# Prologue of a decoder-layer kernel rearranged, and identity transposes put where TensorE idles

## The chip, the cores and the metric

One core of a Trainium2 chip runs the whole kernel. The metric is the device time of one execution in microseconds. A core has five engines with instruction queues of their own: PE (TensorE, matrix products into PSUM), DVE (VectorE), ACT (ScalarE), POOL (GpSimd) and SP, which here only issues transfers. They meet through semaphores: an instruction waits until a counter has reached a value, and raises another one when it is done. Each queue runs strictly in the order in which its program is written.

## What is computed

One decoder layer over four batches (B = 4) of 512 rows by 256 columns, in float32. Cut to what matters:

```python
# 1. attention, 16 heads of depth 16, on squared distances
qh, kh, vh = heads(x @ Wq), heads(x @ Wk), heads(x @ Wv)
dist = maximum(q_norm - 2.0 * qk + k_norm, 0.0)      # 512 x 512 per head
scores = where(strictly upper triangle, exp(-gamma * 0.25 * dist), 0.0)
x1 = layernorm(x + (scores @ vh) @ Wo)
# 2. "cross attention": the context's Gram matrix, lower triangle, applied to x1
x2 = layernorm(x1 + x1 + (tril(ctx @ ctx.T) @ x1))
# 3. linear layer, input and weight rounded to an fp8 grid with one scale per tensor
out = layernorm(x2 + fake_fp8(x2) @ fake_fp8(weight).T + bias)
```

The scale of the third step needs the largest |x2| of all four batches, so that step runs once, after the last batch.

## The kernel before

**The work of a batch.** PE transposes x (line 399). ACT and DVE split it into a high and a low part, and PE makes k and q from them by `project` (L414), four units u = 0 to 3: k and q of the first eight heads, then of the other eight. ACT copies each unit out (`piece_1`, L725 and L727) and squares it (L731), DVE takes the rest (`rests`, L930). SP writes these pieces to DRAM and reads them back (`load`, L311) as two stacked operands, `k_stack` and `q_stack`, with 48 rows of pieces and 4 more for norms per half. Two of the four are norms (`norms`, L426, and `norms_back`, L330), the other two are ones. With them one product gives the whole exponent.

**The eight steps of the scores.** `distances(b, p)` (L484) makes two heads' exponents, `exps` on ACT (L755, L759) their exponentials, `clamp` on DVE (L947) one head's clipping, and `mask` on POOL (L1252, L1255) its triangle. `attend(b, g)` (L519) multiplies four heads by v (`values`, L447). There is one PSUM buffer for exponents, so `distances` of step p + 1 waits for all `exps` of step p. The first eight heads are steps 0 to 3.

**The rest of a batch.** `project_out` (L533) and a layer norm give x1, whose inverse root POOL takes with `pow` (L1270). `ctx_transposed` (L464) and `context_gram` (L477) make the Gram matrix, `attend_context` (L550) applies it, a second norm follows, and `x2_transposed` (L559) transposes.

**How it is staged.** A prologue loads the weights, projects batch 0, and then runs batch 0's scores, its Gram matrix and batch 1's projections. Then `period(n)` for n = 1, 2 mixes the scores of batch n with the second half of batch n - 1 and the projections of batch n + 1; period 3 has no projections, period 4 no scores. The end quantises x2, adds the residual by a scaled identity (L687), multiplies by the weight (L696) and normalises (L1194 to L1214, L897). In every queue the order is written out by hand.

**The ones.** POOL fills `ones`, two rows of `y`, and SP copies it by four transfers into the ones rows of both stacks; PE waits for `ones_in` before `distances(0, 0)`.

**Transposes of the identity.** `warmed` (L615) is on PE only at the start: 26 transposes of the identity into an unused PSUM bank before x arrives, and 8 after.

## Time and profile before

| what | us |
|---|---|
| time, median of 3 runs | 273.66 (273.14 to 273.92) |
| the profiled execution's own time | 272.52 |
| its span, first to last instruction | 270.7 |
| PE busy | 207.6 (77%) |
| DVE busy | 161.2 (60%) |
| ACT busy | 138.4 (51%) |
| POOL busy | 98.4 (36%) |
| mean granted clock of PE | 0.893 |

The profile is of one execution. The span is 1.8 us shorter than that execution's time, and its time 1.1 us below the median. "Busy" is the time in which an engine executes; a granted clock of 1.00 is 2.4 GHz and 0.50 is 1.2 GHz. The chain of waits is followed back from the last instruction, at each step to what released it; what stands in it set the end in this execution.

### The profile page before, as it was taken

Reading aid. Unit: us, or ns where it says so; the run is one execution under the profiler, and the core shown is the slowest. Engines: PE = TensorE matmul, PEld = TensorE weight load, DVE = VectorE, ACT = ScalarE, POOL = GpSimd, SP = SyncE. Lnnn points to the kernel's source line nnn. Section 1 sums busy time; section 2 is a strip of 40 time slices with the busy share of each in tenths; the row PEclk is TensorE's granted clock in tenths of the full one; section 3 lists DMA queues with packets and bytes.
Section 4 is the critical chain, followed back from the end, with each engine's and each line's share of the span. In section 5 each row is a group of like instructions: output and inputs, shape, how many; then the busy total and the mean of one; then the engine's idle time right before and its main releaser. Section 6 shows DMA issues by size and latency. Waiting matters only on the chain.

```text
span 270.7 us, 4059 instructions
## 1 busy us (share of the span) xinstructions
PE 207.6 (77%) x1385; PEld 134.8 (50%) x1385; DVE 161.2 (60%) x335; ACT 138.4 (51%) x225; POOL 98.4 (36%) x182
## 2 busy tenths in 40 slices
PE   7868496786699959779999977999688858379220
PEld 7617264551267545535866653586364446235110
DVE  1745626645127585583389858249968163776992
ACT  3743459765257725544877754577753300060245
POOL 4000333532432274354445535535776420500322
PEclk9988869996789968999999999999999997759755
DMA  4965995599596149729903895970000000000035
GB/s 162 339 201 139 252 241 104 189 223 296 122 160 143 61 173 189 229 73 193 199 13 116 217 181 212 190 133 7 0 0 2 0 0 0 0 2 0 0 117 194
DMA packets 17674, 34.33 MB, mean 127 GB/s; under 512 B 1784, under 2 KB 9336, under 8 KB 16312
## 3 DMA queue, kind: packets, MB, share of 16 engines
q1 hardware_dynamic: 16536, 32.98, 49.0%
q10 hardware_dynamic: 1120, 1.11, 1.3%
q8 instruction: 11, 0.18, 0.3%
q14 instruction: 7, 0.06, 0.1%
HBM read 18.75 MB, written 15.20 MB: 125 GB/s over the span
## 4 chain that ended last, share of the span: by engine, by line
PE 56%; DVE 15%; ACT 9%; issue 8%; DMA 7%; POOL 2%; SPq 1%; ACTq 0%; POOLq 0%; DVEq 0%
PE o_ps L519 12%; PE m_ps L550 7%; PE m_ps L477 7%; PE m_ps L533 5%; PE m_ps L414 5%; PE m_ps L447 4%; PE z_ps L484 4%; ACT e_sb L755 3%; DMA piece_dram<-piece 3%; PE s_ps L484 3%; DMA q_stack<-piece_dram 3%; PE s_ps L687 2%; DVE y L1194 2%; PE m_ps L559 2%; DVE e_sb L947 2%
## 5 line engine op out<-in xcount | busy, mean ns | idle before, releaser
L947 DVE TENSOR_SCALAR e_sb<-e_sb,clamp_hi,clamp_lo 128x1280 f32<-128x1280 f32 x64 | 59.8, 964 | 43.3 <-ACT e_sb L759 43.3
L755 ACT ACTIVATE e_sb<-s_ps 128x1024 f32<-128x1024 f32 x64 | 62.9, 1034 | 29.9 <-PE s_ps L484 29.9
L1252 POOL TENSOR_SCALAR_AFFINE_SELECT e_sb<-e_sb 128x384 f32<-128x384 f32 x64 | 45.4, 709 | 77.2 <-DVE e_sb L947 77.2
L519 PE MATMUL o_ps<-e_sb,v_sb 128*32 128x128 f32 (+3 forms) x512 | 42.2, 474 | 4.5 <-ACT oT L765 2.8
L519 PEld LDWEIGHTS o_ps<-e_sb,v_sb 128*32 128x32 f32 x512 | 16.6, 117 | 30.3 <-issue 24.6
L484 PE MATMUL z_ps<-q_stack,k_stack 52*128 52x256 f32 x64 | 23.5, 367 | 10.2 <-ACT e_sb L759 3.6
L484 PE MATMUL s_ps<-q_stack,k_stack 52*128 52x512 f32 (+2 forms) x192 | 28.2, 344 | 0.0
L550 PE MATMUL m_ps<-x,gram 128*128 128x256 f32 x80 | 22.0, 427 | 7.3 <-DVE x L1002 3.3
L1270 POOL TENSOR_TENSOR rstd<-var_eps,neg_half 128x2 f32<-128x2 f32 x16 | 12.5, 855 | 31.6 <-DVE var_eps L974 24.5
L477 PE MATMUL m_ps<-cT 128*128 128x512 f32 (+3 forms) x64 | 20.7, 481 | 2.8 <-DVE cT L953 2.8
L1255 POOL TENSOR_SCALAR_AFFINE_SELECT e_sb<-e_sb 128x128 f32<-128x128 f32 x64 | 22.5, 352 | 0.0
L484 PEld LDWEIGHTS z_ps<-q_stack,k_stack 52*128 52x128 f32 x64 | 12.2, 191 | 20.2 <-issue 9.5
L550 PEld LDWEIGHTS m_ps<-x,gram 128*128 128x128 f32 x80 | 16.1, 210 | 11.8 <-issue 7.8
L484 PEld LDWEIGHTS s_ps<-q_stack,k_stack 52*128 52x128 f32 x192 | 21.4, 193 | 0.0
L759 ACT ACTIVATE e_sb<-z_ps 128x512 f32<-128x512 f32 x32 | 19.8, 619 | 0.0
L477 PEld LDWEIGHTS m_ps<-cT 128*128 128x128 f32 x64 | 11.9, 215 | 10.3 <-issue 8.3
L777 ACT ACTIVATE gram<-m_ps 128x512 f32<-128x512 f32 (+1 forms) x12 | 6.3, 528 | 19.1 <-PE m_ps L477 19.1
L533 PE MATMUL m_ps<-wo_sb,oT 128*128 128x256 f32 x64 | 15.3, 385 | 0.8 <-ACT oT L765 0.8
L1002 DVE TENSOR_SCALAR x<-y,mean_var,rstd 128x256 f32<-128x256 f32 x32 | 12.6, 450 | 4.2 <-POOL rstd L1270 4.1
L1329 POOL TENSOR_TENSOR row_rstd<-row_var,neg_half 128x2 f32<-128x2 f32 x8 | 5.6, 705 | 24.2 <-DVE row_var L1207 24.2
L792 ACT ACTIVATE x2T<-m_ps 128x512 f32 (+1 forms) x4 | 2.4, 597 | 21.9 <-PE m_ps L559 21.9
L533 PEld LDWEIGHTS m_ps<-wo_sb,oT 128*128 128x128 f32 x64 | 11.6, 190 | 2.7 <-issue 1.0
(154 smaller groups left out, 347.0 us busy)
## 6 DMA issues: line engine op xcount, KB each, us to landing
piece_dram<-piece SPq DMA_DIRECT2D x16, 512.0 KB, 3.7
k_stack<-piece_dram SPq DMA_DIRECT2D x14, 384.0 KB, 6.0
q_stack<-piece_dram SPq DMA_DIRECT2D x14, 384.0 KB, 8.4
piece_dram<-piece SPq DMA_DIRECT2D x16, 256.0 KB, 5.2
x2b<-in_x SPq DMA_DIRECT2D x4, 512.0 KB, 11.4
c_in<-in_ctx SPq DMA_DIRECT2D x4, 512.0 KB, 12.5
out_x<-x2b SPq DMA_DIRECT2D x8, 256.0 KB, 2.1
k_stack<-piece_dram SPq DMA_DIRECT2D x2, 288.0 KB, 4.7
```

The costliest lines, as they stand in the source:

```text
L414: last = mm(bank[:, 0:S], w[:, k, c * P:(c + 1) * P], a[:, k, :], start=(n == 0), stop=(n == 3 * C - 1))
L477: last = mm(m_ps[i % 2][:, at:at + w], cT[:, k, j * P:(j + 1) * P], cT[:, k, j * P:S], start=(k == 0), stop=(k == C - 1))
L484: return mm(dst, k_stack[rows, n, j * P:(j + 1) * P], q_stack[rows, n, 0:w], start=True, stop=True)
L519: last = mm(o_ps[32 * q:32 * q + 32, 0:w], v_sb[:, j, head(n), :], e_sb[:, slot, KEY_AT[j]:KEY_AT[j] + w], start=(g % 2 == 0 and j == 3), ...
L533: last = mm(m_ps[p][:, (t % 2) * E:(t % 2 + 1) * E], oT[:, c, t * P:(t + 1) * P], wo_sb[:, c, :], start=(c == 0), stop=(c == C - 1))
L550: last = mm(m_ps[0][:, (t % 2) * E:(t % 2 + 1) * E], gram[:, at:at + P], x1[:, j, :], start=(j == 0), stop=(j == t))
L755: act_fn(e_sb[:, slot:slot + 2, i * S:(i + 1) * S], s_ps[i][:].rearrange("p (h s) -> p h s", h=2), ACT.Exp).then_inc(exp_done, 1)
L759: act_fn(e_sb[:, slot:slot + 2, 2 * S:PACK], z_ps[:].rearrange("p (h s) -> p h s", h=2), ACT.Exp).then_inc(exp_done, 1)
L947: nc.vector.tensor_scalar(e, e, clamp_hi[:, head(h):head(h) + 1], clamp_lo[:, head(h):head(h) + 1], ALU.min, ALU.max).then_inc(clamped, 1)
L1002: nc.vector.tensor_scalar(dst[:, t, :], y[:, t, :], mean_var[:, t, 0:1], rstd[:, t:t + 1], ALU.subtract, ALU.mult).then_inc(normed, 1)
L1252: g.affine_select(out=blocks, in_=blocks, compare_op=ALU.is_gt, fill=0.0, base=0, pattern=[[0, 3], [-1, P]], channel_multiplier=1)
L1255: g.affine_select(out=block0, in_=block0, compare_op=ALU.is_gt, fill=0.0, base=0, pattern=[[-1, P]], channel_multiplier=1).then_inc(masked, 1)
```

## The change

1. **Ones.** The buffer `ones` and SP's four transfers go. DVE fills all of `q_stack` with 1.0 as its first instruction, POOL all of `k_stack` in place of `ones`; the loads of unit 0 wait for both (`ones_set` 2).
2. **SP in batch 0.** `norms_back(0, 0)` moves behind the loads of the other heads of units 0 and 1.
3. **Batch 0's order.** The weights' transposes and `values(0)` run before the second `norms_first`; batch 1's transposes and projections move up between `distances(0, 0)` and `(0, 3)`; batch 0's Gram matrix moves down to steps 5 to 7. ACT and DVE follow; on DVE `weight_largest` moves up and `quantise_weight` down to step 5.
4. **POOL.** Two small instructions, a product and a `pow` on constants, come before the first mask.
5. **Periods 1 to 3.** `attend_context(n - 1, 1)` is split around the last projection, `attend(n, 2)` around the second context transpose; ACT's `heads_out(n, 0)` moves from between the parts of step 7 to behind step 5; some DVE steps change places by one or two.
6. **Transposes of the identity** (`idled`) on PE: 24 and 30 in period 4, 4 and 8 at the end, into a free PSUM bank.

```diff
@@ SP
-            sp.wait_ge(ones_set, 1)
-            for z in range(2):
-                for stack, row in ((q_stack, NORM + 2), (k_stack, NORM)):
-                    sp.dma_start(stack[HALF * z + row:HALF * z + row + 2].bitcast(F32),
-                                 ones.rearrange("p (a s) -> p a s", a=1).to_broadcast([2, H // 2, S])).then_inc(ones_in, 16)
...
+                if u == 0:
+                    sp.wait_ge(ones_set, 2)
...
-            norms_back(0, 0, 32)
             load(0, 0, True, slice(1, QUAD))
             load(0, 1, True, slice(1, QUAD))
+            norms_back(0, 0, 32)
@@ PE, period
+            def idled(times):
+                for _ in range(times):
+                    tr(s_ps[1][:, 0:P], ident[:], ident[:])
...
+                if not scores:
+                    idled(24)
                 attend_context(n - 1, 0, prep)
...
-                attend_context(n - 1, 1)
+                attend_context(n - 1, 1, False, (2,))
                 if prep:
                     project(n + 1, 3, m_ps[1])
+                attend_context(n - 1, 1, False, (3,))
...
                     ctx_transposed(n, 0, prep)
-                    attend(n, 2)
+                    attend(n, 2, (3, 2))
                     ctx_transposed(n, 1, prep)
+                    attend(n, 2, (1, 0))
...
+                else:
+                    idled(30)
                 x2_transposed(n - 1, 0, scores)
@@ PE, batch 0
+            distances(0, 0, True)
+            project(1, 0, m_ps[0])
+            distances(0, 1, True)
+            project(1, 1, m_ps[1])
+            distances(0, 2, True)
+            attend(0, 0)
+            project(1, 2, m_ps[1])
+            distances(0, 3, True)
+            project(1, 3, m_ps[1])
+            distances(0, 4, True)
+            norms(1)
+            attend(0, 1)
+            distances(0, 5, True)
             ctx_transposed(0, 0, True, True)
             ctx_transposed(0, 1, True, True)
+            distances(0, 6, True)
             context_gram(0, 0)
             context_gram(0, 1)
+            distances(0, 7, True)
             context_gram(0, 2)
...
             attend(0, 2)
@@ PE, end
+            idled(4)
             pe.wait_ge(amax_column, 1)
...
+            idled(8)
             pe.wait_ge(ident_scaled, 1)
@@ ACT, period
                     exps(n, 5)
+                    heads_out(n, 0)
...
-                    heads_out(n, 0)
                     exps(n, 7, (1, 2))
@@ DVE
+            nc.vector.memset(q_stack[:].bitcast(F32), 1.0).then_inc(ones_set, 1)
@@ POOL
-            g.memset(ones, 1.0).then_inc(ones_set, 1)
+            g.memset(k_stack[:].bitcast(F32), 1.0).then_inc(ones_set, 1)
...
+            pool.wait_ge(exp_free, 2)
+            g.tensor_tensor(row_var[:, 0:2], neg_half[:, 0:2], neg_half[:, 0:2], ALU.mult).then_inc(const_step, 1)
+            pool.wait_ge(const_step, 2)
+            g.tensor_tensor(row_rstd[:, 0:2], row_var[:, 0:2], neg_half[:, 0:2], ALU.pow)
```

On ACT, in batch 0, the program before has from the first exponentials on (e_sb are the exponentials, gram the Gram matrix, xT_high batch 1's x, piece and square its projections):

```order
L755 ACTIVATE e_sb<-s_ps 128x2x512 x2
L759 ACTIVATE e_sb<-z_ps 128x2x256
L777 ACTIVATE gram<-m_ps 128x512
L755 ACTIVATE e_sb<-s_ps 128x2x512 x2
L759 ACTIVATE e_sb<-z_ps 128x2x256
L777 ACTIVATE gram<-m_ps 128x512
L777 ACTIVATE gram<-m_ps 128x256
L755 ACTIVATE e_sb<-s_ps 128x2x512 x2
L759 ACTIVATE e_sb<-z_ps 128x2x256
L708 ACTIVATE xT_high<-m_ps 128x512 x2
```

The changed program has at the same place:

```order
L718 ACTIVATE xT_high<-m_ps 128x512 x2
L765 ACTIVATE e_sb<-s_ps 128x2x512 x2
L769 ACTIVATE e_sb<-z_ps 128x2x256
L737 ACTIVATE piece<-m_ps 128x512
L741 ACTIVATE square<-m_ps 128x512
L765 ACTIVATE e_sb<-s_ps 128x2x512 x2
L769 ACTIVATE e_sb<-z_ps 128x2x256
L735 ACTIVATE piece<-m_ps,q_scale 128x512
L741 ACTIVATE square<-m_ps 128x512
```

Batch 1's projections now stand where the Gram matrix stood, and its x ahead of the exponentials.

On PE, from the second half of the last batch to the end, the program before has:

```order
L533 MATMUL m_ps<-wo_sb,oT 128x256 x8
L550 MATMUL m_ps<-x,gram 128x256 x10
L559 MATMUL m_ps<-ident,x 128x128 x8
L677 MATMUL o_ps<-ident,fin 1x128
L679 MATMUL z_ps<-square 128x1
L687 MATMUL s_ps<-x2b,square 128x512 x4
```

The changed program has there (all four groups of identity transposes are line 563):

```order
L531 MATMUL m_ps<-wo_sb,oT 128x256 x8
L563 MATMUL s_ps<-ident 128x128 x24
L548 MATMUL m_ps<-x,gram 128x256 x10
L563 MATMUL s_ps<-ident 128x128 x30
L558 MATMUL m_ps<-ident,x 128x128 x8
L563 MATMUL s_ps<-ident 128x128 x4
L686 MATMUL o_ps<-ident,fin 1x128
L688 MATMUL z_ps<-square 128x1
L563 MATMUL s_ps<-ident 128x128 x8
L697 MATMUL s_ps<-x2b,square 128x512 x4
```

Nothing else on PE changed places there.

On POOL, the changed program has ahead of the first mask (row_var and row_rstd are used here for the two small instructions alone; the trace before names the ISA row of its line 1270 MODIFY_POOL_CONFIG):

```order
L1311 ISA
L1311 ISA fin<-amax 128x1
L1313 ISA
L1313 TENSOR_TENSOR row_var<-neg_half 128x2
L1315 TENSOR_TENSOR row_rstd<-row_var,neg_half 128x2
L1258 AFFINE_SELECT e_sb<-e_sb 128x3x128
```

In the program before, that third ISA row stood in period 1, ahead of the first inverse roots:

```order
L1255 AFFINE_SELECT e_sb<-e_sb 128x128
L1270 ISA
L1270 TENSOR_TENSOR rstd<-var_eps,neg_half 128x2 x2
L1252 AFFINE_SELECT e_sb<-e_sb 128x3x128
```

It moved from the periods to the prologue, and there is one such row in either program.

## Rows read from the trace of the kernel before

**Rows 1.** Chain of waits, whole span: start us, us, what runs.

```profile
14.05 8.09 DMA piece_dram<-piece
...
25.48 7.38 DMA q_stack<-piece_dram
...
65.51 4.38 PE o_ps L519 x32
...
77.21 1.63 PE m_ps L447 x12
...
97.66 2.90 PE m_ps L550 x6
...
130.02 1.62 PE m_ps L447 x12
...
147.31 1.38 PE m_ps L550 x6
...
154.18 3.28 PE m_ps L550 x14
...
163.23 1.03 ACT e_sb L755
...
167.41 4.57 PE m_ps L477 x16
...
176.65 1.62 PE m_ps L447 x12
```

**Rows 2.** Busy time by stretch: us, busy per engine, PEclk, DMA share, GB/s.

```profile
19.00:20.00 1.00, 1.00 (x4) 0.00 (x0) 0.17 (x1) 0.00 (x0) 0.00 (x0) 0.50 0.20 66
20.00:21.00 1.00, 1.00 (x7) 0.83 (x5) 0.09 (x1) 0.59 (x1) 0.00 (x0) 0.50 0.13 51
```

**Rows 3.** DMA issues of the ones rows: count, KB each.

```profile
q_stack<-y SPq DMA_DIRECT2D x2, 32.0 KB
```

**Rows 4.** Timeline of POOL in period 1: start, us, instruction, [idle before].

```profile
93.36 1.54 POOL L1270 TENSOR_TENSOR rstd<-var_eps,neg_half 128x2 f32<-128x2 f32 x2 [7.03 <-issue]
```

**Rows 5.** The instructions of line 1270: duration ns, first and last start.

```profile
L1270 POOLq MODIFY_POOL_CONFIG  x2: 12/12/12, 86.4 to 86.4; - x2
```

**Rows 6.** Timeline of ACT, DVE and POOL in batch 0.

```profile
36.42 1.80 DVE L947 TENSOR_SCALAR e_sb<-e_sb,clamp_hi,clamp_lo 128x1280 f32<-128x1280 f32 x2 [4.62 <-ACT e_sb L759]
...
39.28 0.29 POOL L1255 TENSOR_SCALAR_AFFINE_SELECT e_sb<-e_sb 128x128 f32<-128x128 f32 x1
...
48.98 1.94 ACT L755 ACTIVATE e_sb<-s_ps 128x1024 f32<-128x1024 f32 x2 [1.81 <-PE s_ps L484]
...
51.29 0.70 ACT L725 ACTIVATE piece<-m_ps,q_scale 128x512 fp32r<-128x512 f32 x1
```

**Rows 7.** Timeline at the start: a POOL memset of 2048 columns.

```profile
2.19 1.80 POOL L1302 MEMSET v_sb<- 128x2048 f32 x1
```

**Rows 8.** Timeline at the start: the identity transposes on PE.

```profile
1.83 4.47 PE L615 MATMUL o_ps<-ident 128*128 128x128 f32 x26 [1.83 <-POOL ident L1299]
```

**Rows 9.** Busy time by stretch at the start, columns as in rows 2.

```profile
2.00:3.00 1.00, 1.00 (x6) 1.00 (x7) 0.33 (x2) 0.09 (x1) 1.00 (x2) 1.00 0.52 180
...
5.00:6.00 1.00, 1.00 (x11) 1.00 (x10) 0.00 (x0) 0.85 (x1) 0.00 (x0) 1.00 0.14 36
```

**Rows 10.** Timeline of the end, after the last batch's scores.

```profile
223.26 2.90 PE L550 MATMUL m_ps<-x,gram 128*128 128x256 f32 x6 [3.31 <-DVE x L1002]
...
234.42 1.97 PE L559 MATMUL m_ps<-ident,x 128*128 128x128 f32 x8 [4.19 <-DVE x L1002]
...
237.36 0.58 PE L679 MATMUL z_ps<-square 1*128 1x1 f32 x2 [0.75 <-DVE square L1175]
...
239.15 5.95 PE L687 MATMUL s_ps<-x2b,square 128*128 128x512 f32 x8 [1.21 <-DVE square L1182]
...
248.37 1.91 PE L696 MATMUL s_ps<-wqT,e_sb 128*128 128x256 bf16 x16
...
249.01 1.42 DVE L1194 BATCH_NORM_STATS2 y<-s_ps 128x6 f32<-128x256 f32 x4 [2.09 <-PE s_ps L696]
```

More of the change, by code:

```diff
@@ L454, in ctx_transposed @@
                 pe.wait_ge(c_in_ld, 16 * (n + 1))
-                if first:
-                    pe.wait_ge(v_act, c + 1)
+                if first and c == 0:
+                    pe.wait_ge(squared, 5)
+                    pe.wait_ge(rest_dve, 5)
+                elif first:
+                    pe.wait_ge(norm_rest, 2)
                 elif c == 0:
@@ L535, in project_out, with attend_context @@
                 last.then_inc(wo_mm, 1)
-            def attend_context(b, p, prep=False):
+            def attend_context(b, p, prep=False, rows=None):
                 if p == 0:
@@ L545, in attend_context @@
                     pe.wait_ge(rest_dve, 4 * b + 9)
-                for t in (2 * p, 2 * p + 1):
+                for t in rows or (2 * p, 2 * p + 1):
                     pe.wait_ge(normed, 8 * b + t + 1)
@@ L551, in attend_context @@
                                   start=(j == 0), stop=(j == t))
-                last.then_inc(xat_mm, 1)
+                if t % 2:
+                    last.then_inc(xat_mm, 1)
             def x2_transposed(b, c, scores):
@@ L1023, in period @@
                 ln_sums(n - 1, 0, 1)
-                if scores:
-                    clamp(n, 4)
                 if prep:
@@ L1029, in period @@
                 if scores:
-                    clamp(n, 5)
+                    clamp(n, 4)
                 ln_out(n - 1, 0, 0)
@@ L1033, in period @@
                 if scores:
-                    clamp(n, 6)
+                    clamp(n, 5)
                 if prep:
```

101 lines of the change are left out of this document (40 added, 61 removed).

## The prediction

> **What bounds the kernel now.** I read the chain of waits first, since it names what set the end. It is not one engine: PE holds 56% of it, and between PE's pieces stand DMA, ACT, DVE and "issue". Four places in it have something to give. First the wait for batch 0's stacks: a store that began at 14.05 is on the chain for 8.09 us, and the load of q_stack that ends it for 7.38, so step 1 of the scores starts at 32.9 [rows 1]. Then period 1: from its first `values` at 77.21 to the next period's at 130.02 are 52.81 us, while period 2 takes 176.65 - 130.02 = 46.63 [rows 1]. The programs of the two are the same, so 6.18 us of period 1 are no work. Third, the Gram matrix at the end of each period waits for ACT and DVE (ACT's part of step 7 at 163.23, the matmuls at 167.41 [rows 1]). Fourth the end, where PE works at the lower clock: the residual's matmuls L687 run from 239.15 until the weight's matmuls follow at 248.37, and DVE waits 2.09 us for these [rows 10]. I sum against the profiled execution (272.52 us, 1.1 below the median of 273.66) and take the gains off the median.
>
> **Period 1: 6.2 us.** POOL had nothing left to do after 86.3 and began the first inverse root at 93.36, after 7.03 us for which the profile has no releaser [rows 4]; a MODIFY_POOL_CONFIG of that line stands at 86.4 [rows 5]. The later instructions of the line show no such gap. So I read the 7 us as a preparation that is needed once, before the first `pow`. In its wake x1 came late and PE idled, and the first `attend_context` ran at half clock, 2.90 us against 1.38 for the same six matmuls a period later [rows 1]. The change puts two small instructions of this kind into the prologue, where POOL has a hole of some 20 us between the weights' maximum and the first mask; there 7 us cost nothing (its cover would be gone only if the first mask came before about 20 us; it comes after 33). Period 1 then takes what period 2 takes: 52.81 - 46.63 = 6.2 us. If the preparation had to be repeated after masks, the gain would be 0, but then periods 2 and 3 would show it now.
>
> **Periods 1 to 3: 4.2 us.** In periods 1 and 2 the last projection moves ahead of 8 of the 14 matmuls of L550, which take 8/14 of 3.28 = 1.9 us [rows 1]. Step 7's distances (0.7 us) now lie between projection and norms, so the norms end some 1.2 us earlier. ACT's copy of the heads (0.6 us, as any copy of 512 columns from PSUM) is no longer between the parts of step 7, but behind step 5, where ACT would wait for PE anyway. Together 1.8 us, all of it in front of DVE's last clamps and so of the Gram matrix: 3.7 us for two periods. What is late next there is DVE, which has about a microsecond left before those clamps. Period 3 has no projection; it gets the 0.6 us of the copy, of which I take 0.5. The small exchanges on DVE lie beside a PE that works without a gap: 0.
>
> **The start and the stacks.** The ones cost SP four issues and 4 x 32 KB [rows 3] of transfers that touch two partitions each. From 18 to 21 us only 0.13 to 0.20 of the 16 DMA engines are busy, that is two or three, at 51 to 66 GB/s [rows 2], while everyone waits for the pieces. I take it that the ones sit on the same two or three; 128 KB at 57 GB/s are 2.3 us. The bounds are 0 (another cause) and 2.6. Moving `norms_back` behind the loads brings the last load 1.2 us forward (four issues), but the norms now land behind 1.2 MB, so `distances(0, 0)`, which ran at 26.6 in the shadow of the load, starts when everything is there: 32.9 - 2.3 - 1.2 + about 1 = 30.4 us. In their place are two memsets of 4096 columns. POOL's costs twice the 1.80 us of 2048 columns [rows 7], 3.6 us, in front of work that has time until 18. DVE's has no row: at the 0.73 ns per column of a clamp (0.94 us for 1280) it is 3.0 us, at the rate of DVE's statistics (1.42 us for 4 x 256 [rows 10]) 5.7. I take 3.6, the nearest kind of instruction; DVE's first needed result is at 6.4 us, so it is free, and costs 0.7 at the far end.
>
> POOL's masks take 1.1 us in place of 0.5 where DVE clamps beside them (a pair is done 3.2 us after its exponentials, 36.4 to 39.57 [rows 6]). If the memset held POOL up in the same way, the identity, and with it the first transposes, would come up to 4.7 us late. The Trainium skill ("SBUF — State Buffer", Who interferes with whom) says that a DVE instruction with at most one SBUF input outside the 2-port modes does not contend with GpSimd; by that rule it costs nothing here. No row shows a large memset on DVE, so this stays open.
>
> **Batch 0: 0, between +5 and -10.** From d0 = 30.4 on I follow the new order by rows: distances to exponentials 0.7 us, exponentials 2.35, a piece and its square 1.05 (48.98, 51.29 and 52.3 [rows 6]), masks 3.2 after the exponentials, `attend` 2.35, a projection 1.65. Step 1's exponentials end 7.3 us after d0. Then: masks 3.2, attend(0, 0) 2.35, projection 1.65, piece 1.05, exponentials 3 2.35, masks of heads 4 to 7 and the norms 3.6, attend(0, 1) 2.35, distances and exponentials 5 3.1, two clamps and the context's copy 2.6, two thirds of the Gram matrix 3.4 (of 4.57 [rows 1]), step 7 3.1, masks 3.2, attend(0, 3) 2.35: values(1) at 72 us, against 77.2. That is with the high clock. At the low clock `attend` takes 4.38 [rows 1], each of three 2.0 more, the Gram matrix 3.4, projection and norms 1.8, the distances and attend(0, 2) 3.3 more: 87 us. PE is idle for over 2 us three times on this path (before attend(0, 0), the norms and the Gram matrix), and such gaps precede the low clock in this trace; on the other hand the work after each is long. I take about one low stretch per gap, 5 us: 77, no gain. So the earlier projections give nothing by themselves; what they shorten at the turn to period 1 is used up by gaps within batch 0.
>
> **The end: 4.3 us.** The 24 transposes fill the 3.31 us before `attend_context` [rows 10], the 30 the 4.19 us before x2's transposes [rows 10]. At the start 6 such transposes were counted from 2 to 3 us and 11 from 5 to 6 [rows 9], 0.2 and 0.1 us each, and nothing but transposes had run on PE [rows 8]: they brought the clock up. At 0.1 us each they take some 2.5 and 3 us and end before the work comes. Then the six matmuls take 1.5 in place of 2.90: 1.4 us. The x2 transposes take about 1.0 for 1.97, of which DVE's maximum beside them lets 0.5 through; L679 0.3 for 0.58. Of the sixteen records of L687 the first eight take 5.95 us, the last eight, from about 245 on, 3.4, or 0.43 each [rows 10]; sixteen at that price are 6.9 for 9.2 us: 2.3. DVE then goes on when its own work is done, at 246.1 instead of 249.01 [rows 10]. 1.4 + 2.9 = 4.3. The groups of 4 and 8 stand where PE waits for DVE.
>
> The Trainium skill ("TensorE: Matmul & The Clock Gate", Part 4: PE-mode transpose) speaks against this: transposes do not count as PE being busy, the high clock does not engage. The trace disagrees in the count above. By the skill this term would turn to the loss of the first rival.
>
> **Sum.** 6.2 + 3.7 + 0.5 + 0 + 4.3 = 14.7 us; 273.66 - 14.7 = **259.0 us**.
>
> **Rivals.**
> - *The transposes don't hold the clock.* At 0.2 us each they last 4.8, 6.0, 0.8 and 1.6 us, beyond the gaps by 1.5, 1.8, 0.8 and 0.4: 4.3 us of gain become 4.5 of loss, 267.8 us. Against it is the count at the start. Chance 0.08.
> - *Batch 0 keeps the high clock:* 254 us. Its gaps are hardly longer than those that had no such effect at 40 to 60 us. Chance 0.15.
> - *Batch 0 worse than taken* (the ones were not the cause of the late store, or more low stretches): 261.5 to 266 us. Chance 0.11.
> - *The first inverse root still waits,* because the preparation is undone by the masks: 265.2 us. Chance 0.05.
> - *DVE's memset holds up POOL:* 263.7 us. Chance 0.03.
> - *Slower.* One mechanism: PE's clock. The new order leaves PE waiting for masks in batch 0; if it is at 1.2 GHz from `distances(0, 0)` to `attend(0, 3)`, that costs 10 us against my sum, and if transposes don't raise it, 8.8 more: 277.8 us. It is slower than before from 14.7 us of such loss on. For it speaks 0.50 in the stretches from 19 to 21 us [rows 2]; against it that long work has always brought the clock back. Chance 0.03.
>
> **Numbers.** Forecast 259.0 (256.5 to 261.5) with 0.55. The range 253.5 to 265.5 takes in the forecast, the high clock, most of the worse batch 0, the inverse root and the memset. Three thousandths is about what this measurement can tell from no change: faster by more 0.96, within it 0.01, slower 0.03.
>
> **What would show it.** POOL's first inverse root follows DVE's variance within 0.2 us, and period 1 is as long as period 2 to a microsecond. The two stores' tail before 20 us is shorter by 2 us, and the first distances start at 29 to 32. Values(1) starts at 75 to 79 us. The Gram matrix of period 2 begins some 35.5 us after that period's values (37.4 before). From 219 us of the old count on the granted clock stays 1.00 until the weight's matmuls, and L687 takes 6.9 us. I am wrong if batch 0 takes another length by over 3 us, or if PE falls to 0.50 behind the identity transposes.

## Result and the profile after

The changed kernel takes **258.34 us** (median of 6 runs, 256.54 to 258.93) against 273.79 us (6 runs, 271.67 to 274.94) of the kernel before on the same chip: a ratio of 0.944, 95% interval 0.940 to 0.948. 259.0 us were predicted, 253.5 to 265.5 the range. The profiled execution is a short one of 256.54 us with a span of 254.8 us; the span of before was 270.7 us.

The chain of waits after the change answers to [rows 1] (start us, us, what runs; the line numbers are about two lower on TensorE: L519 is now L517, L550 is L548, L477 is L475, L447 is L442):

```profile
14.10 2.75 DMA piece_dram<-piece
...
21.52 6.23 DMA q_stack<-norm_dram
...
39.11 4.00 PE o_ps L517 x32
...
60.14 5.09 PE m_ps L475 x12
...
73.84 1.62 PE m_ps L442 x12
...
98.58 1.54 PE m_ps L548 x6
...
143.79 1.55 PE m_ps L548 x6
...
155.02 4.57 PE m_ps L475 x16
...
164.27 1.61 PE m_ps L442 x12
...
182.16 4.06 PE o_ps L517 x32
...
205.08 3.71 PE m_ps L531 x16
```

To be read there: the tail of the second store fell from 8.09 to 2.75 us; the first `values` of period 1 start at 73.84 and no more at 77.21; L548's six matmuls take the same 1.55 us in period 1 and in period 2 (before, 2.90 and 1.53, of which 1.38 are on the chain). Other work now stands at half clock: `attend` at 39.11 and 182.16 (4.0 us in place of 2.36) and the first Gram matmuls (60.14). Before, it was `attend` at 65.51 (4.38 us) and the Gram matmuls at 34.38.

`values(2, 0)` follows at 119.0 us (TensorE's timeline), so I can cut both spans at the same instructions and compare stage by stage. All numbers are us; "period" is from `values` to the next period's `values`, period 3 to the output projection's sixteen matmuls (205.08; 216.26 before), "end" from there to the end of the span. The first line is before, the second after, the rest are the experiments of the next section, so that one can look back to it. Each line is one profiled execution:

```
kernel               values(1)  period 1  period 2  period 3   end    span
before                 77.2      52.8      46.6      39.6     54.4   270.7
after                  73.8      45.2      45.2      40.8     49.7   254.8
a1_no_idle             74.9      45.3      45.3      40.8     55.5   261.8
a2_no_prime            76.2      51.0      45.2      39.1     50.0   261.6
b1_prime               78.2      46.7      46.7      41.3     55.2   268.1
b2_ones                75.0      53.4      46.7      39.6     54.5   269.2
c1_order0_back         73.8      45.3      45.2      39.1     49.8   253.2
c2_periods_back        75.6      46.7      46.7      39.6     49.7   258.2
v1_norms_first         70.5      45.2      45.2      39.1     49.7   249.7
v2_warm                71.0      45.2      45.2      39.1     49.7   250.2
v3_both                70.2      45.2      45.2      39.1     49.8   249.5
d1_warm_p3             75.6      45.2      45.2      39.1     49.7   254.9
d2_only24              76.0      45.2      45.3      39.1     52.3   257.9
v4_two                 69.8      45.3      45.2      39.1     49.7   249.1
```

Of the 15.9 us between the two spans, 3.4 lie in batch 0, 7.6 in period 1, 1.4 in period 2, 4.7 in the end, and period 3 gives 1.2 back.

**POOL.** The timeline of POOL in the prologue after the change:

```profile
13.39 0.38 POOL L1311 PARTITION_ALL_REDUCE fin<-amax  x1 [6.36 <-issue]
20.91 0.19 POOL L1313 TENSOR_TENSOR row_var<-neg_half 128x2 f32<-128x2 f32 x1 [7.14 <-issue]
21.18 0.74 POOL L1315 TENSOR_TENSOR row_rstd<-row_var,neg_half 128x2 f32<-128x2 f32 x1
```

And in period 1, where [rows 4] had the 7.03 us:

```profile
84.57 1.35 POOL L1276 TENSOR_TENSOR rstd<-var_eps,neg_half 128x2 f32<-128x2 f32 x2 [1.61 <-DVE var_eps L983]
```

The preparation is there again, 7.14 us without a releaser, but in front of the new instruction at 20.91, where nothing waits for POOL. The first inverse root of period 1 now follows DVE's variance. `partition_all_reduce` has a gap without a releaser ahead of it too, 6.36 us; before, a longer wait for the weights' maximum stood there, in which such a gap wouldn't show.

**The memsets.** The timeline of DVE at the start:

```profile
1.71 3.47 DVE L1086 MEMSET q_stack<- 128x4096 f32 x1 [1.71 <-PEq L1351]
```

And that of POOL:

```profile
1.48 0.29 POOL L1305 TENSOR_SCALAR_AFFINE_SELECT ident<-ident 128x128 f32<-128x128 f32 x1 [0.49 <-POOL ident L1303]
1.73 3.51 POOL L1307 MEMSET k_stack<- 128x4096 f32 x1
5.18 1.81 POOL L1308 MEMSET v_sb<- 128x2048 f32 x1
```

DVE's takes 3.47 us (3.6 taken), POOL's 3.51 beside it, and the 2048 columns of v_sb 1.81 as before [rows 7]. So POOL keeps its rate beside DVE (3.51 us is twice 1.80), and the identity, finished at 1.77, isn't late: the rival that the memset would cost 4.7 us is out. That agrees with the Trainium skill ("SBUF — State Buffer", Who interferes with whom). What DVE's memset takes without POOL's beside it no run shows.

**The end.** TensorE's timeline, which answers to [rows 10]:

```profile
208.61 2.78 PE L563 MATMUL s_ps<-ident 128*128 128x128 f32 x24
212.08 1.53 PE L548 MATMUL m_ps<-x,gram 128*128 128x256 f32 x6 [0.69 <-DVE x L1011]
...
217.53 3.44 PE L563 MATMUL s_ps<-ident 128*128 128x128 f32 x30
221.88 1.09 PE L558 MATMUL m_ps<-ident,x 128*128 128x128 f32 x8 [0.91 <-DVE x L1011]
...
224.10 0.38 PE L688 MATMUL z_ps<-square 1*128 1x1 f32 x2 [0.49 <-DVE square L1181]
...
225.69 3.70 PE L697 MATMUL s_ps<-x2b,square 128*128 128x512 f32 x8 [0.19 <-DVE square L1188]
```

The 24 transposes take 2.78 us and the 30 take 3.44, 0.115 us each, and end 0.7 and 0.9 us before the work comes. The six matmuls take 1.53 us (2.90 before), the transposes of x2 1.09 (1.97), L688 0.38 (0.58), and the first eight residual matmuls 3.70 (5.95). The rows of busy time show the granted clock at 1.00 from 186 us on; its first smaller value stands at 236 to 238:

```profile
222.00:224.00 2.00, 1.62 (x13) 1.25 (x13) 2.00 (x5) 0.60 (x1) 2.00 (x1) 1.00 0.00 0
...
236.00:238.00 2.00, 0.00 (x0) 0.00 (x0) 1.93 (x4) 0.00 (x0) 0.10 (x1) 0.76 0.00 0
```

### The profile page after: what moved, and what is told of

Same layout as the page of the kernel before. It is cut to its first block, busy times and chain, and to the rows that moved or that the text cites. A ratio compares the mean times of both kernels' runs of the same rounds, so it can differ in the third digit from the quotient of the medians.

```text
span 254.8 us, 4195 instructions
## 1 busy us (share of the span) xinstructions
PE 204.7 (80%) x1451; PEld 136.5 (54%) x1451; DVE 162.6 (64%) x335; ACT 138.6 (54%) x225; POOL 105.1 (41%) x184
## 4 chain that ended last, share of the span: by engine, by line
PE 43%; DVE 20%; DMA 11%; ACT 8%; issue 6%; POOL 6%; SPq 4%; POOLq 0%; ACTq 0%; DVEq 0%
PE o_ps L517 10%; PE m_ps L409 6%; PE m_ps L548 6%; PE m_ps L475 6%; DMA x2b<-in_x 5%; PE m_ps L531 4%; DVE e_sb L956 3%; POOL e_sb L1258 3%; PE m_ps L442 3%; ACT e_sb L765 3%; DMA q_stack<-norm_dram 2%; PE z_ps L482 2%; DVE e_sb L1082 2%; DVE y L1200 2%; PE s_ps L482 2%
## 5 line engine op out<-in xcount | busy, mean ns | idle before, releaser
L956 DVE TENSOR_SCALAR e_sb<-e_sb,clamp_hi,clamp_lo 128x1280 f32<-128x1280 f32 x64 | 58.8, 957 | 46.0 <-ACT e_sb L769 45.9
L1258 POOL TENSOR_SCALAR_AFFINE_SELECT e_sb<-e_sb 128x384 f32<-128x384 f32 x64 | 49.6, 776 | 74.9 <-DVE e_sb L956 74.9
L517 PE MATMUL o_ps<-e_sb,v_sb 128*32 128x128 f32 (+3 forms) x512 | 41.7, 465 | 6.2 <-POOL e_sb L1261 6.2
L517 PEld LDWEIGHTS o_ps<-e_sb,v_sb 128*32 128x32 f32 x512 | 15.7, 115 | 29.6 <-issue 18.8
L482 PE MATMUL s_ps<-q_stack,k_stack 52*128 52x512 f32 (+2 forms) x192 | 27.6, 338 | 0.0
L475 PE MATMUL m_ps<-cT 128*128 128x512 f32 (+3 forms) x64 | 19.9, 463 | 4.8 <-DVE cT L962 4.8
L1261 POOL TENSOR_SCALAR_AFFINE_SELECT e_sb<-e_sb 128x128 f32<-128x128 f32 x64 | 21.5, 336 | 0.0
L548 PE MATMUL m_ps<-x,gram 128*128 128x256 f32 x80 | 19.6, 388 | 1.5 <-DVE y L969 0.8
L475 PEld LDWEIGHTS m_ps<-cT 128*128 128x128 f32 x64 | 11.2, 199 | 12.8 <-issue 10.3
L548 PEld LDWEIGHTS m_ps<-x,gram 128*128 128x128 f32 x80 | 14.5, 189 | 4.8 <-issue 1.4
```

Source lines behind the costliest of these rows:

```text
L475: last = mm(m_ps[i % 2][:, at:at + w], cT[:, k, j * P:(j + 1) * P], cT[:, k, j * P:S], start=(k == 0), stop=(k == C - 1))
L482: return mm(dst, k_stack[rows, n, j * P:(j + 1) * P], q_stack[rows, n, 0:w], start=True, stop=True)
L517: last = mm(o_ps[32 * q:32 * q + 32, 0:w], v_sb[:, j, head(n), :], e_sb[:, slot, KEY_AT[j]:KEY_AT[j] + w], start=(g % 2 == 0 and j == 3), ...
L548: last = mm(m_ps[0][:, (t % 2) * E:(t % 2 + 1) * E], gram[:, at:at + P], x1[:, j, :], start=(j == 0), stop=(j == t))
L956: nc.vector.tensor_scalar(e, e, clamp_hi[:, head(h):head(h) + 1], clamp_lo[:, head(h):head(h) + 1], ALU.min, ALU.max).then_inc(clamped, 1)
L1258: g.affine_select(out=blocks, in_=blocks, compare_op=ALU.is_gt, fill=0.0, base=0, pattern=[[0, 3], [-1, P]], channel_multiplier=1)
```

## Experiments

Each run is compared with the kernel before on its own chip; medians of before were 273.2 to 274.9 us there. The same program shows batch 0 with different lengths: `values(1)` stands at 73.8, 74.9, 75.6, 75.6, 76.0 and 76.2 us in the six profiles whose batch 0 is that of the changed kernel. Its own profile was the earliest of them. So I take single profiles for stages, and medians for sums. A difference of one or two us in batch 0 between two single profiles shows nothing by itself.

**1. The identity transposes taken out** (a1_no_idle).

```diff
-                if not scores:
-                    idled(24)
...
-                else:
-                    idled(30)
...
-            idled(4)
...
-            idled(8)
```

> The changed kernel without the 66 identity transposes of its last batch and end (idled(24), idled(30), idled(4), idled(8) taken out); all else as changed. My theory: they hold TensorE's clock through its waits, and that is worth 4.3 to 4.7 us. Then the time is 258.3 + 4.5 = 262.8 us, the granted clock falls to 0.50 twice behind 205 us, and from L531 of the last batch (205 us) to the end of the span there are 54 us as before the change, not 49.7. Rival one, that transposes don't hold the clock: the same clock and the same time with or without them, 258.3, or up to 4.5 us less where they stand in PE's way (253.8). Rival two, that the end was shortened by the new order of DVE's work in the last batch: 258.3 too, but with the clock falling.

Measured: 263.01 us (261.57 to 264.49), 4.7 more than after the change; the end takes 55.5 us in place of 49.7. TensorE's timeline of the end of this run:

```profile
213.33 1.89 PE L548 MATMUL m_ps<-x,gram 128*128 128x256 f32 x6 [3.31 <-DVE x L1005]
216.01 5.83 PE L548 MATMUL m_ps<-x,gram 128*128 128x256 f32 x14 [0.78 <-DVE y L963]
226.03 1.97 PE L558 MATMUL m_ps<-ident,x 128*128 128x128 f32 x8 [4.19 <-DVE x L1005]
...
230.76 5.71 PE L691 MATMUL s_ps<-x2b,square 128*128 128x512 f32 x8 [1.21 <-DVE square L1182]
```

The rows of busy time of the same run, columns as in [rows 2]:

```profile
216.00:218.00 2.00, 1.99 (x5) 1.64 (x6) 0.74 (x2) 0.00 (x0) 0.00 (x0) 0.50 0.00 0
...
226.00:228.00 2.00, 1.97 (x9) 1.68 (x9) 1.41 (x3) 0.60 (x1) 1.95 (x1) 0.50 0.00 0
```

The clock falls to 0.50 in both places. That is more loss than the 4.3 us that I had put down, since here the fourteen matmuls of L548 also run at half clock (5.83 for 3.29), which they hadn't done before the change; the stage is 5.8 us longer, the median 4.7. What the Trainium skill says ("TensorE: Matmul & The Clock Gate", Part 4: PE-mode transpose), that the high clock doesn't engage for transposes, would have made this run as fast as the changed kernel or faster; the measurement decides against it for these transposes (128x128, f32, of the identity).

**2. Only the first 24 kept** (d2_only24).

```diff
-                else:
-                    idled(30)
...
-            idled(4)
...
-            idled(8)
```

> The changed kernel with only the first 24 of its identity transposes (those ahead of the last attend_context); the 30, the 4 and the 8 are taken out. It splits the prediction's term for the end: 1.4 us for these, 2.9 for the others. By the prediction's split 258.3 + 2.9 = 261.2 us, with the transposes of x2, L679 and the sixteen residual matmuls (9.2 us) at the low clock again. Rival, that once the clock is up it stays up for the rest of the end: 258.3 us.

Measured: 259.28 us (258.06 to 260.87), with an end of 52.3 us, 2.6 longer than with all. L558 takes 1.97 us again and the first eight of the residual's matmuls 5.45. So the split holds in the stages: 2.9 predicted for the later groups, 2.6 found. The median moves by only 0.9, with a ratio of 0.947 (0.939 to 0.955) that overlaps that of the full change, so the time alone would not have told it. In this profile period 3 is 1.7 us shorter than in the changed kernel's (39.1), which experiment 5 takes up; 2.6 less 1.7 are the 0.9.

**3. POOL's two instructions taken out** (a2_no_prime).

```diff
-            pool.wait_ge(exp_free, 2)
-            g.tensor_tensor(row_var[:, 0:2], neg_half[:, 0:2], neg_half[:, 0:2], ALU.mult).then_inc(const_step, 1)
-            pool.wait_ge(const_step, 2)
-            g.tensor_tensor(row_rstd[:, 0:2], row_var[:, 0:2], neg_half[:, 0:2], ALU.pow)
```

> The changed kernel without POOL's two small instructions of the prologue (the product and the pow on two columns). My theory, a preparation that is paid once before the first pow: the first inverse root of period 1 has 7.0 us in front of it without a releaser, period 1 lasts 51.4 us and not 45.2, the time is 258.3 + 6.2 = 264.5 us. Rival, that the wait in period 1 lay under other work and the order of the periods brought its gain: no more than 2 us are lost, 258.3 to 260.3.

Measured: 263.10 us (261.49 to 263.41). The wait is back in POOL's timeline, and period 1 lasts 51.0 us:

```profile
92.84 1.54 POOL L1276 TENSOR_TENSOR rstd<-var_eps,neg_half 128x2 f32<-128x2 f32 x2 [7.49 <-issue]
```

5.8 us are lost in period 1, but only 4.8 in the median. Period 3 is 1.7 us shorter here (39.1): its `attend` of heads 4 to 7 runs at the high clock (2.36 us), which gives that much back in this profile. Experiment 5 takes that up.

**4. The two instructions alone** (b1_prime): the same four lines added to the kernel before.

> The kernel before the change with only POOL's two small instructions added in the prologue. My theory: period 1 takes what period 2 takes, 46.6 us in place of 52.8, and 273.8 - 6.2 = 267.6 us. Rival, that the gain is there only together with the new order, since another wait (DVE's clamps, the Gram matrix) ends last without it: 270 to 273.8 us.

Measured: 269.15 us (268.27 to 270.08), ratio 0.983 (0.975 to 0.990). Period 1 takes 46.7 us as period 2 does, exactly as expected, 6.1 us less than before; and again period 3 is longer, 41.3 in place of 39.6, with `attend` at 4.05 us. The gain of 6.2 was right where it was computed; 1.7 of it are lost two periods later. Nor was the place in the prologue free in the old order. POOL's timeline there:

```profile
35.23 0.18 POOL L1307 TENSOR_TENSOR row_var<-neg_half 128x2 f32<-128x2 f32 x1 [10.90 <-issue]
```

The gap is 10.90 us here and not 7, and the first mask stands at 36.20, where it stood at 31.02 before; batch 0 is a microsecond longer in this profile (78.2). In the changed order the maximum of the weights, and with it the gap, comes 8 to 10 us earlier, and the two instructions are done by 24.4 us in every profile.

**5. Twelve identity transposes ahead of that `attend`** (d1_warm_p3).

```diff
                 if scores:
                     distances(n, 5)
+                    if not prep:
+                        for _ in range(12):
+                            tr(m_ps[1][:, 0:P], ident[:], ident[:])
                     attend(n, 1)
```

> The changed kernel with 12 identity transposes ahead of attend of heads 4 to 7 in the last period with scores, nothing else. It asks why period 3 became 1.2 us longer and not 0.5 shorter. Theory: TensorE had waited 2.4 of the 5 us before it and the clock had fallen, attend took 4.06 us and not 2.36; with the transposes it takes 2.36 and the time is 258.3 - 1.7 = 256.6 us. Rival, that VectorE's new order made the masks late and the clock is beside the point: 258.3 us.

Measured: 257.22 us (254.81 to 259.29), ratio 0.938 (0.931 to 0.946): 1.1 us below, which the time alone can't tell from no change. The stage can: period 3 takes 39.1 us in place of 40.8. Busy time in the stretch before and at `attend` (columns as in [rows 2]), after the change:

```profile
180.00:182.00 2.00, 0.50 (x7) 0.29 (x3) 1.97 (x5) 1.77 (x2) 2.00 (x5) 1.00 0.00 0
182.00:184.00 2.00, 1.84 (x12) 0.59 (x16) 2.00 (x3) 0.66 (x2) 1.25 (x3) 0.60 0.00 0
```

And in a2_no_prime:

```profile
188.00:190.00 2.00, 0.70 (x8) 0.50 (x6) 1.97 (x4) 1.56 (x2) 2.00 (x5) 1.00 0.00 0
190.00:192.00 2.00, 1.64 (x20) 0.66 (x24) 2.00 (x4) 0.86 (x2) 1.25 (x3) 1.00 0.00 0
```

And in c1_order0_back (experiment 8), whose period 3 is the same program too:

```profile
180.00:182.00 2.00, 0.55 (x8) 0.35 (x4) 1.97 (x5) 1.71 (x2) 2.00 (x5) 1.00 0.00 0
182.00:184.00 2.00, 1.80 (x24) 0.73 (x28) 2.00 (x3) 0.72 (x2) 1.25 (x2) 1.00 0.00 0
```

In all three TensorE waits for the masks: 0.50, 0.70 and 0.55 us busy of 2. In the first the clock then drops to 0.60, in the others it stays at 1.00. The program is the same there, and the wait is as long. Nor is it the moment, counted from the start of the span: `attend` starts at 182.16 after the change and takes 4.06 us, at 182.20 in c1_order0_back and takes 2.36. Of the ten profiles in which this wait is not filled, three have the low clock there (after, a1_no_idle, b1_prime) and seven the high one. So what decides it stays open.

That the twelve transposes are what kept the clock up in this run is therefore not shown by it alone, since most profiles without them kept it too; all four with such transposes (this one, v2_warm, v3_both, v4_two) have the high clock. The account of period 3 doesn't need it: the new order saves 0.5 us (39.6 in the three kernels with the old order and the high clock, 39.1 in those with the new), and where the clock falls it takes 1.7.

**6. The order inside the periods put back** (c2_periods_back).

```diff
-            def attend_context(b, p, prep=False, rows=None):
+            def attend_context(b, p, prep=False):
...
-                    attend(n, 2, (3, 2))
+                    attend(n, 2)
...
                     exps(n, 5)
-                    heads_out(n, 0)
```

(and VectorE's sequence in `period` as before the change)

> The changed kernel with the order inside the periods as it was, on TensorE (attend_context whole, attend(n, 2) whole), ScalarE (heads_out between the parts of step 7) and VectorE; identity transposes stay. Theory from the traces: periods 1 and 2 take 46.6 us each again and not 45.2, so 258.3 + 2.8 = 261.1 us, less up to 1.7 if attend of period 3 then meets the high clock (259.4). Rival, the prediction's size of 1.85 a period and 0.5 in the third: 262.5 us. Rival, that the order is worth nothing and periods 1 and 2 differ from before only by the start they got: 258.3 us.

Measured: 259.92 us (259.57 to 260.53). Periods 1 and 2 take 46.7 us each, period 3 39.6 with the high clock: 1.45 and 1.45 and 0.5 us. The stages fit the expectation from the traces; its 259.4 us and the measured median are 0.5 apart, the rivals' 262.5 and 258.3 are 2.6 and 1.6 away.

**7. The ones alone** (b2_ones): in the kernel before, the four transfers replaced by the two memsets.

```diff
-            sp.wait_ge(ones_set, 1)
-            for z in range(2):
-                for stack, row in ((q_stack, NORM + 2), (k_stack, NORM)):
-                    sp.dma_start(...)
...
+            nc.vector.memset(q_stack[:].bitcast(F32), 1.0).then_inc(ones_set, 1)
...
-            g.memset(ones, 1.0).then_inc(ones_set, 1)
+            g.memset(k_stack[:].bitcast(F32), 1.0).then_inc(ones_set, 1)
```

> The kernel before the change with only the ones changed: the two stacks are set to one by VectorE and GpSimd, and SP's four transfers of 32 KB go. Theory as in the prediction, 128 KB at the rate of two or three DMA engines: the first load of the stacks is issued 2.3 us earlier than at 20.2 us, at 17.9, and the time is 271.5 us. Theory after the traces: the four transfers stand in front of the packets of the second store on the two engines that they use and hold it up for 5.3 us; then the load is issued at 14.9 us, the first values of period 1 begin 3.4 to 5.3 us earlier than at 77.2, and the time is 268.5 to 270.4 us. Rival, that the store was late for another cause, such as the order of the projections: 273.8 us and the load still at 20.

Measured: 271.66 us against 274.05 of the kernel before on its chip (median of 10 runs; nine lie from 270.83 to 274.52, one at 266.29, and no interval is given for the ratio). The 2.4 us between the medians are thus not clear of noise. SP's timeline, the last part of the second store and the first two loads, in the kernel before:

```profile
14.05 0.33 SPq L297 DMA_DIRECT2D piece_dram<-piece  x1
20.22 0.80 SPq L311 DMA_DIRECT2D k_stack<-piece_dram  x2
22.16 0.77 SPq L311 DMA_DIRECT2D q_stack<-piece_dram  x2
```

And with the ones changed:

```profile
14.89 0.33 SPq L289 DMA_DIRECT2D piece_dram<-piece  x1
15.83 0.81 SPq L305 DMA_DIRECT2D k_stack<-piece_dram  x2
17.66 0.77 SPq L305 DMA_DIRECT2D q_stack<-piece_dram  x2
```

The load of `q_stack` is the one that waits for this store (that of `k_stack` waits for the pair of stores before it). From the store's issue to that load are 8.11 us before and 2.77 now: 5.3 us less, by the ones alone. The store itself moves the same bytes. b1_prime, the only other profile with the four transfers, has 7.32 us there. So the cause of the late store is the one that I had named, and its size at the store is more than twice the 2.3 us. In the time it was the prediction's number that came out (271.5 us) and not that of the theory after the traces (268.5 to 270.4): `values(1)` is only 2.2 us earlier. The stores themselves were issued 0.8 us later in this profile (14.89 for 14.05), and at the end of batch 0 TensorE waits longer ahead of `distances(1, 0)`, 4.12 us without a releaser at 64.98 where it was 2.50 at 69.89. What I can't show is why 128 KB hold up a store for 5.3 us: at the 57 GB/s of [rows 2] they are 2.3, and the trace doesn't list the ones' landing. That stays open.

**8. Batch 0's order put back** (c1_order0_back), which puts `norms_back(0, 0)` ahead of the remaining loads too; memsets, POOL's instructions, periods and transposes stay.

```diff
             load(0, 1, True, slice(0, 1), stack_first)
+            norms_back(0, 0, 32)
             load(0, 0, True, slice(1, QUAD))
             load(0, 1, True, slice(1, QUAD))
-            norms_back(0, 0, 32)
...
+            ctx_transposed(0, 0, True, True)
+            ctx_transposed(0, 1, True, True)
...
             distances(0, 0, True)
-            project(1, 0, m_ps[0])
+            context_gram(0, 0)
```

> The changed kernel with the order of batch 0 as it was (the context's transposes and Gram matrix first, the projections of batch 1 later, norms_back ahead of the remaining loads); memsets, pow in the prologue, periods and identity transposes stay. Theory: of the 3.4 us that batch 0 gained, 2.4 are the ones' (their own run) and 1.0 the order's, so 258.3 + 1.0 = 259.3 us. Rival one, that the order carries all of it, since the ones' gain is used up by the later steps: 261.7 us. Rival two, that the new order costs as much as it brings, as the prediction took it, or more: 257.5 to 258.5 us.

Measured: 255.24 us (254.36 to 257.44), 3.1 us below the changed kernel. None of my three numbers was that. The ratio is 0.937 (0.928 to 0.945), which touches the 0.944 (0.940 to 0.948) of the changed kernel, so all that is clear is that the new order of batch 0, with the norms behind the loads, brings no gain. Period 3 is 1.7 us shorter than in the changed kernel's profile, with `attend` at the high clock, and that is no merit of the old order. The two profiles with the old order and memsets have `values(1)` at 75.0 and 73.8 (mean 74.4), the six with the new order at 75.4 in the mean. The chain of waits shows what the old order had against it:

```profile
59.84 2.36 PE o_ps L514 x32
62.20 5.65 issue
69.32 4.49 PE o_ps L514 x32
```

"issue" is a wait without a releaser in the profile; TensorE goes on with `distances(1, 0)`, for which SP issues batch 1's norms at 64.78 (SP's timeline), and then `attend` runs at half clock. The new order removes this wait (`distances(1, 0)` follows without a gap at 69.34), and is still no earlier. So something else in it costs as much. Two things came in together, the order and the norms behind the loads, and the next run takes them apart.

**9. Only `norms_back` put back** (v1_norms_first): the changed kernel with the one line moved, as in the first lines of the diff above.

> The changed kernel with norms_back(0, 0) put back ahead of the remaining loads, nothing else. Theory: the norms' 64 KB then land by 22 us, distances(0, 0) and the projection behind it run while the loads still come (at 22 us in place of 28.1), distances(0, 1) starts at some 29 us in place of 32.4 and the values of period 1 1 to 2.5 us earlier: 255.8 to 257.3 us. Rival, that norms_back has to wait for its place behind the packets of the first loads and puts the last load off by 1.2 us: 258.3 to 259.5 us.

Measured: **253.14 us** (251.50 to 255.16), ratio 0.929 (0.921 to 0.937), 5.2 below the changed kernel and clear of its interval. Its profile, the shortest of its four runs, is 5.1 us shorter than the changed kernel's: 3.3 in batch 0 (`values(1)` at 70.5 for 73.8) and 1.7 in period 3, where the clock stayed up (39.1 for 40.8). TensorE's timeline at the first distances, after the change:

```profile
28.08 0.55 PE L482 MATMUL z_ps<-q_stack,k_stack 52*128 52x256 f32 x1 [6.80 <-DMA q_stack<-norm_dram]
```

And in this run:

```profile
22.58 0.35 PE L482 MATMUL z_ps<-q_stack,k_stack 52*128 52x256 f32 x1 [0.62 <-DVE n_piece L949]
...
23.75 0.50 PE L409 MATMUL m_ps<-xT_high,wk_high 128*128 128x512 f32 x1 [0.27 <-DVE xT_low L923]
...
29.24 0.39 PE L482 MATMUL z_ps<-q_stack,k_stack 52*128 52x256 f32 x1 [3.83 <-DMA q_stack<-piece_dram]
```

The norms' 64 KB land in time for `distances(0, 0)` at 22.58, with the projection at 23.75 in the shadow of the loads, and the wait for the loads comes after that work (3.83 us at 29.24, where the projection of the changed kernel had just begun). In batch 0 the ones are then worth some 3.3 us (77.7, the mean of the two profiles with the ones' transfers, to 74.4), the new order 3.9 (74.4 to 70.5), and norms behind the loads cost 3.3 against the changed kernel's own profile and 4.9 against the mean of six (70.5 to 75.4). All of it has one or two profiles on a side, and the six alone spread over 2.4 us, so these are good to one or two microseconds.

**10. Waits filled in batch 0 and period 3** (v2_warm): the changed kernel with identity transposes, 60 ahead of `distances(0, 0)`, 18 ahead of `attend(0, 0)`, 18 ahead of the first Gram matmuls, 14 ahead of period 3's `attend`.

> The changed kernel with more identity transposes where TensorE waits and the clock then fell: 60 ahead of distances(0, 0), 18 ahead of attend(0, 0), 18 ahead of batch 0's Gram matrix, 14 ahead of attend of heads 4 to 7 in the last period with scores. Theory: at some 0.1 us each they fit the waits, the clock stays 1.00 from 5 to 237 us, the projection takes 1.6 in place of 2.9, attend(0, 0) 2.36 in place of 4.00, the Gram's twelve matmuls 3.4 in place of 5.1, attend of period 3 2.36 in place of 4.06: up to 6 us on TensorE, 4 of it on the path, 254.3 us. Rival one, that ACT and DVE are late behind these places anyway: 257 to 258.3 us. Rival two, that the transposes run beyond the waits: 259 to 261 us.

Measured: **251.67 us** (250.96 to 252.03), ratio 0.921 (0.914 to 0.928); 6.7 us below the changed kernel, and more than I had expected. The granted clock is 1.00 in every stretch of 2 us from 20 to 76 us; from 23 to 29.7 nothing but transposes runs on TensorE, where the changed kernel, which waits there, falls to 0.50 from 26 us on. That is the plainest sign that they hold the clock. In the profiles 2.8 us of the gain are in batch 0 and 1.7 in period 3. `attend(0, 0)` takes 2.36 us, the twelve Gram matmuls 3.69, `values(1)` stands at 71.0. The 60 took 6.74 us and ended at 29.7, later than the stacks came in the changed kernel (27.75): the count was too high.

**11. Both** (v3_both): `norms_back` first, and 28 behind the first projection, 10, 18 and 12 at the other three places. And **12. both, with only the 18 and the 12** (v4_two).

```diff
             distances(0, 6, True)
+            pe.wait_ge(cT_act, 1)
+            for _ in range(18):
+                tr(m_ps[0][:, 0:P], ident[:], ident[:])
             context_gram(0, 0)
```

> The changed kernel with norms_back(0, 0) back ahead of the remaining loads and identity transposes at four waits, their counts fitted to the waits at the measured 0.115 us each: 28 behind the first projection of batch 1, 10 ahead of attend(0, 0), 18 ahead of batch 0's Gram matrix, 12 ahead of attend of heads 4 to 7 in the last period with scores. Theory, that both gains add where they don't share a place: the run with norms_back alone had values(1) at 70.5 us with the Gram matrix at the low clock for 2.8 us, so values(1) at 67.7 us and 253.1 - 2.8 - 0.5 = 249.8 us. Rival, that both shortened the same wait and batch 0 is then bound by ScalarE's exponentials and the second half's stacks: 251.5 us or more.

> The changed kernel with norms_back(0, 0) back ahead of the remaining loads and identity transposes at two waits alone: 18 ahead of batch 0's Gram matrix and 12 ahead of attend of heads 4 to 7 in the last period with scores. Theory: where four groups gave 251.0 us, the 28 behind the first projection filled a wait whose end they may have put off (they ended at 31.3 us, the loads come at some 29.2), so without them batch 0 is up to 1.5 us shorter, 249.5 to 250.5 us. Rival, that batch 0 now ends with the landing of batch 1's norms in the stacks (TensorE waited 2.1 us for it in the run with four groups) whatever TensorE does before: 251 us. Second rival, that without the 28 the clock falls over the first projections as it did with norms_back alone (0.57 from 30 to 34 us) and costs more than they did: 252 us.

Measured: 251.01 us (250.17 to 254.31; ratio 0.918, 0.910 to 0.926) and **250.86 us** (249.49 to 253.46; ratio 0.912, 0.906 to 0.918). The gains didn't add: `values(1)` is at 70.2 and 69.8, not at 67.7. v3_both lies between its expectation (249.8) and its rival (251.5 or more); v4_two is nearer to its first rival (251) than to the range of its theory (249.5 to 250.5), by less than its runs are apart. The times alone decide neither; the profiles speak for the rivals, an end of batch 0 that is set elsewhere. The chain of waits of v4_two:

```profile
37.16 10.96 DMA piece_dram<-piece
52.27 10.39 DMA norm_dram<-n_piece
67.40 11.29 DMA x2b<-in_x
```

It runs through batch 1's pieces, its norms and batch 2's rows of x, which land at 78.69 in period 1, for 33 us with little of TensorE in between. The norms are issued at 52.27 behind stores and loads and take 10.39 us; TensorE waits for them again ahead of `distances(1, 0)` (2.13 us in v3_both, 0.87 in v4_two, both without a releaser, so that it is the norms is read from SP's timeline). In v3_both this is the last wait of batch 0; in v4_two `attend` then waits 0.28 us more for POOL's mask. So transfers now stand close to everything in the way: the 38 transposes more or less between the two kernels moved `values(1)` by 0.3 us. v4_two is 7.5 us below the changed kernel and 24 below the kernel before.

## Why the prediction was right, point by point

**Sum.** 14.7 us predicted, 15.4 between the medians, 15.9 between the spans. It is right within its own range, but two of its terms are wrong in size and cancel in part: periods 1 to 3 gave 1.6 beyond the inverse root's 6.2, not 4.2, and batch 0 gave 3.4, not 0. That the sum came within 0.7 us of the median is in that part luck.

**Period 1, 6.2 us: right.** 5.8 lost when taken out, 6.1 won when put in alone. That the place in the prologue is free held for the changed order; in the old one it was not (experiment 4).

**Periods 1 to 3, 4.2 us: the mechanism right, the size too high.** Two times 1.85 were two times 1.45 (46.67 to 45.22). The Gram matrix of period 2 starts 36.0 us after its period's `values` (155.02 - 119.0), 37.4 before, 35.5 predicted. Of the steps, the "1.2 us earlier" norms are the one that was too optimistic. TensorE's timeline, before and after:

```profile
161.06 1.06 PE L426 MATMUL m_ps<-square,norm_w 128*32 128x512 f32 x8 [1.38 <-DVE piece L930]
```

```profile
149.22 1.06 PE L421 MATMUL m_ps<-square,norm_w 128*32 128x512 f32 x8
```

They start 31.04 us after the period's `values` before (at 130.02) and 30.17 after (at 119.05), 0.9 earlier: the wait of 1.38 us for DVE's piece is gone, and TensorE's own work sets their start. With the 0.6 us of the copy that would make the 1.4 found. Period 3's 0.5 was right, but the changed kernel's profile has its `attend` at half clock there, and 1.7 us went that way.

**The start.** The term for the ones, 128 KB at 57 GB/s, 2.3 us, is mis-sized: the store landed 5.3 us sooner. The load started 5.3 us earlier than before (14.95 for 20.22), and the first distances came at 28.1, not 30.4, a microsecond ahead of the 29 to 32 that I had named.

**Batch 0, "0, between +5 and -10".** It was 3.4 in the profile, and 2.4 from the mean of two (77.7) to the mean of six (75.4). The step that failed is the sentence that the norms "now land behind 1.2 MB", which I read as a small loss to the start of step 1: it cost 3.3 to 4.9 us, and hid the 3.9 or so that the new order brings. I had also written that the earlier projections give nothing by themselves. That was wrong: in v1_norms_first, where the first of them runs while the loads are under way, batch 0 is shorter.

**The end, 4.3 us: right.** 4.7 by the stage and by the median. DVE's statistics start 28.3 us after the output projection (233.39 - 205.08) and 32.8 before (249.01 in [rows 10], 216.26), 4.4 less. The residual's sixteen matmuls take 7.0 us (225.69 to 232.7) for the 6.9 predicted. One reading under it does not carry: [rows 9] list a granted clock of 1.00 in both microseconds, so the rise from 6 to 11 transposes there doesn't show that they brought the clock up. What is shown is that they hold it (experiments 1 and 10).

**The rivals.** The transposes hold the clock; the inverse root doesn't wait; DVE's memset doesn't slow POOL's. "Batch 0 keeps the high clock" did not happen by itself: it fell at three places (25 to 32, 39 to 42 and 60 to 63 us). Three were taken, but one of them was another: the norms (50.80) came at the high clock, and the first fall was in the wait for the stacks. v2_warm removed all three.

## What to carry to other kernels

A stall that no releaser explains and that comes once is paid wherever the first such instruction stands, so put one where its engine is idle, and look how long it is there (7.14 us after the change, 10.90 in b1_prime). Count the gain to the end: here the same wait was followed by the low clock in some profiles and not in others. Where work behind a wait of TensorE ran at half clock, fill the wait with transposes of the identity, as many as fit at the measured 0.115 us, and none more. And before giving a small late transfer a place behind a large one, ask which work could run under the large one if the small were there.

## What the hardware showed that I had not expected

- With four transfers of 32 KB to two partitions each, issued 7 to 10 us earlier, a store of 256 KB was on its way for 8.1 us (7.3 in b1_prime); without them for 2.8.
- The same wait of TensorE (0.5 to 0.7 us busy of 2) was followed by the low clock in three of ten profiles and by 1.00 in seven, and at nearly the same moment from the start (182.16 and 182.20) it came out both ways; the price of the low clock was 1.7 us of `attend` each time.
- POOL's gap ahead of the first `pow` was 7.0 to 7.9 us in thirteen profiles, in the prologue as in period 1, and 10.90 in b1_prime; the 64 pairs of masks behind it bring none back.
- A DVE memset and a POOL memset of 4096 columns ran beside each other in 3.47 and 3.51 us, POOL's at its rate alone (1.80 us for 2048).
